# Attention bias read from DRAM head by head, mask added on GpSimd, and a reordered setup

**Profile.** One profiled execution on the slowest core, in us unless ns is written; L12 is line 12 of the kernel. 1 busy time (PEld: TensorE's weight loads), 2 busy tenths in 40 slices (PEclk: granted clock), 3 DMA queues, 4 the chain that ended last, 5 costly groups with the idle time before them and its releaser, 6 DMA issues.

```text
span 1716.1 us, 29312 instructions
## 1 busy us (share of the span) xinstructions
PE 1598.7 (93%) x9328; PEld 1143.7 (67%) x9328; DVE 1301.8 (76%) x3768; ACT 867.4 (51%) x2428; POOL 178.7 (10%) x149
## 2 busy tenths in 40 slices
PE   3797999999999999999999999999999999999975
PEld 2574777677766776677766776677766776665653
DVE  4795677878777877877777877778777878777753
ACT  1314455546465545646456545645457454566640
POOL 2002010110002000110002000110011100010000
PEclk8797999999999999999999999999999999999987
DMA  7870000000000000000000000000000000000000
GB/s 193 124 146 13 1 4 5 2 15 4 4 4 16 1 4 6 3 17 4 4 4 16 1 5 4 5 17 4 4 4 16 1 4 5 4 4 4 4 4 6
DMA packets 24410, 29.53 MB, mean 17 GB/s; under 512 B 2814, under 2 KB 19238, under 8 KB 24262
## 3 DMA queue, kind: packets, MB, share of 16 engines
q1 hardware_dynamic: 23056, 25.96, 6.9%
q0 software_dynamic: 576, 1.71, 0.4%
q10 hardware_dynamic: 630, 0.01, 0.0%
HBM read 18.23 MB, written 9.44 MB: 16 GB/s over the span
## 4 chain that ended last, share of the span: by engine, by line
PE 83%; DVE 5%; issue 4%; ACT 3%; POOL 0%; DVEq 0%; POOLq 0%; ACTq 0%
PE ring L1544 13%; PE ring L1697 9%; PE scores L1641 9%; PE attn_out L1663 9%; PE probs_t L1651 8%; PE ring L1557 8%; PE ring L1610 6%; PE ring L1680 6%; PE ring L1713 5%; PE attn_out L1668 3%; PE ring L1619 2%; PE ring L1705 1%; ACT sb_late L1439 1%; PE ring L1595 1%; DVE sb_late L1936 1%
## 5 line engine op out<-in xcount | busy, mean ns | idle before, releaser
L1936 DVE CUSTOM_DVE_ANT_0 sb_late<-scores,sb_toeplitz,sb_null_s 128x512 f32<-128x512 f32 (+3 forms) x512 | 269.8, 547 | 98.6 <-PE scores L1641 53.7
L1439 ACT ACTIVATE sb_late<-probs_t 128x256 f32<-128x256 f32 (+3 forms) x479 | 209.4, 437 | 254.4 <-PE probs_t L1651 235.4
L1435 ACT ACTIVATE sb_late<-sb_late,sb_minus_max 128x512 f32<-128x512 f32 (+3 forms) x512 | 284.2, 557 | 89.0 <-DVE sb_minus_max L1936 85.1
L1651 PE MATMUL probs_t<-sb_ident,sb_late 128*128 128x128 f32 x1280 | 235.6, 283 | 28.5 <-ACT sb_late L1439 27.2
L1651 PEld LDWEIGHTS probs_t<-sb_ident,sb_late 128*128 128x128 f32 x1280 | 155.0, 142 | 108.4 <-issue 76.3
L1663 PE MATMUL attn_out<-sb_late,sb_values 128*64 128x256 f32 x1280 | 169.9, 395 | 3.9 <-ACT sb_late L1439 3.9
L1557 PE MATMUL ring<-sb_down_w,sb_hidT 128*128 128x256 f32 x640 | 155.4, 382 | 0.0
L1339 POOL TENSOR_TENSOR sb_qss<-sb_qss,sb_minus_half 128x16 f32<-128x16 f32 x32 | 93.3, 2914 | 494.6 <-DVE sb_qss L1904 494.6
L1557 PEld LDWEIGHTS ring<-sb_down_w,sb_hidT 128*128 128x128 f32 x640 | 115.5, 190 | 17.3 <-issue 2.1
L1610 PE MATMUL ring<-sb_wq_w,sb_xnT 128*128 128x512 f32 x256 | 123.8, 609 | 1.5 <-DVE sb_q_low L1922 1.5
L1663 PEld LDWEIGHTS attn_out<-sb_late,sb_values 128*64 128x64 f32 x1280 | 83.1, 138 | 58.8 <-issue 28.1
(11 more groups left out here) (240 smaller groups left out, 2957.4 us busy)
## 6 DMA issues: line engine op xcount, KB each, us to landing
bias_rows<-sb_xnT SPq DMA_DIRECT2D x1, 5120.0 KB, 54.0
sb_x_tok<-in_x_dram SPq DMA_DIRECT2D x8, 512.0 KB, 4.7
sb_toeplitz<-bias_rows SPq DMA_DIRECT2D x16, 256.0 KB, 5.1
out_dram<-sb_late SPq DMA_DIRECT2D x32, 128.0 KB, 1.7
sb_stage<-in_L_cond_w_gate_dram SPq DMA_DIRECT2D x2, 512.0 KB, 6.1
sb_wq_w<-in_L_cond_Wq_dram SPq DMA_DIRECT2D x1, 1024.0 KB
sb_wout_w<-in_L_cond_Wout_dram SPq DMA_DIRECT2D x8, 128.0 KB
sb_down_w<-in_L_cond_w_down_dram POOLq DMA_DIRECT2D x1, 1024.0 KB, 11.7
```

Source lines behind the costliest of these rows:

```text
L1435: act.activation(prob[:, n % 3, 0:width], prob[:, n % 3, 0:width], ACT.Exp, scale=-1.0, bias=minus_max[:, n:n + 1], accum_out=row_sum[:, n ...
L1439: copy_probs(act, q, n, lambda out, in_: act.activation(out, in_, ACT.Copy))
L1651: mm = pe.transpose(probs_t[:, j * P:(j + 1) * P], prob[:, n % 3, j * P:(j + 1) * P], ident[:, :])
L1936: dve.tensor_tensor_reduce(prob[:, n % 3, 0:width], scores[n % 2][:, 0:width], toeplitz[:, h, SEQ - width:SEQ], -1.0, null_s[:, t % 2, 1, ...
```

**Timings so far.**

- median of 3 runs: 1714.31 us (1712.42 to 1716.41)
- profiled execution, time / span: 1718.08 / 1716.1 us
- busy, share of the span: TensorE 93%, its weight loads 67%, VectorE 76%, ScalarE 51%, GpSimd 10%
- mean granted TensorE clock: 0.966
- chain that ended last: TensorE 83%, VectorE 5%, issue 4%, ScalarE 3%; line L1641 (scores) 9%
- bias rows to DRAM: one transfer of 5120 KB, 54.0 us to landing
- shifted bias from DRAM: 16 transfers of 256 KB, median 5.1 us to landing
- store of an output tile: 32 transfers of 128 KB, median 1.7 us to landing
- load of x: 8 transfers of 512 KB, median 4.7 us to landing

**Task.**

```python
q = l2norm(q) * q_scale
k = l2norm(k) * k_scale
sim = jnp.einsum('bhid,bjd->bhij', q, k) * SCALE
h = silu(ln(pos @ w0 + b0, g0)); h = silu(ln(h @ w1 + b1, g1)); h = h @ w2 + b2
bias = jnp.transpose(h[i[:, None] - i[None, :] + n - 1], (2, 0, 1))
sim = sim + concatenate([null_bias, bias], axis=-1)
sim = jnp.where(causal, neg, sim)
sim = jnp.where(m, sim, neg)          # m: the mask of each key, one row per batch element
attn = jax.nn.softmax(sim, axis=-1)
out = jnp.einsum('bhij,bjd->bhid', attn, v)
```

**Patch.**

`toeplitz` is gone. A new step BL, once per slot, reads the shifted bias of that head and width from DRAM into one of four buffers (issued by SyncE when the slot four back has been read), and then GpSimd adds the mask, which VectorE has spread over 128 partitions as bf16 once per element. The scores have three products. VectorE waits for BL ahead of each slot. The setup is reordered: the down weights are transposed and multiplied there instead of in the first section, the null row is prepared early, the bias rows are computed on 128 partitions (each head 8 times) and stored by 8 transfers, and semaphores of loads are split. In the first section, steps 5 to 8 of the weight quantisation run on GpSimd. The order of all instructions is new, since the table of wanted times is.

```diff
-        "MK": "V.9", ...
+        "MK": "V.45", "BL": f"D.35 G{.12 + .29 * w}", ...
-        "S": f"T{(.5, .56, .78, 1.02)[min(2 * i // H, TT - 1)]}", ...
+        "S": f"T{(.4, .43, .58, .77)[min(2 * i // H, TT - 1)]}", ...
-        "WF": f"V{2 * F4H_TIMES[i % F4H]}", "WT": "T.45", "WTr": "A.53", "WD": "T.44", "WDr": "A.53", "WM": "T1.75", "WMr": "A.5",
+        "WF": f"G{F4G_TIMES[i % F4H]}" if i % F4H in F4G else f"V{2 * F4H_TIMES[i % F4H]}", "WT": "T.45", "WTr": "A.53",
+BIAS_SLOTS = 4
+F4G = (5, 6, 7, 8)
+F4G_TIMES = (0, 0, 0, 0, 0, 3.5, 3.5, 3.5, 3.5)
...
-        "S": [("QTr", 2 * n // GRP), ("MK", 0)] + ...
-        "M": [("S", n // 2)] + back("T", n, 3, SLOTS), "X": [("M", n)],
+        "BL": back("M", n, BIAS_SLOTS, SLOTS) + ([("MK", 0)] if n == 0 else []),
+        "S": [("QTr", 2 * n // GRP)] + ...
+        "M": [("S", n // 2), ("BL", n)] + back("T", n, 3, SLOTS), "X": [("M", n)],
...
-    return 0 if a == b == "T" else 200 if a == "T" else 260 if b == "T" else 130
+    return 3500 if (a, b) == ("D", "G") else 0 if a == b == "T" else 200 if a == "T" else 260 if b == "T" else 130
...
-        toeplitz = sb("toeplitz", [P, H, SEQ])
-        mask_one = sb("mask_one", [P, P], BF16)
+        bias = sb("bias", [P, BIAS_SLOTS, SEQ])
+        mask_add = sb("mask_add", [P, 2, SEQ], BF16)
...
# setup, SyncE
                     sp.wait_ge(rows_ready, 1)
-                    sp.dma_start(bias_rows[:, :, :], rows[:, :].unsqueeze(1).broadcast_to([H, P, SEQ + P]))\
-                      .then_inc(rows_stored, 16)
+                    for r in range(COPIES):
+                        sp.dma_start(bias_rows[:, r * H:(r + 1) * H, :],
+                                     rows[r * H:(r + 1) * H, :].unsqueeze(1).broadcast_to([H, H, SEQ + P]))\
+                          .then_inc(rows_stored, 16)
# setup, TensorE
+                    pe.wait_ge(ffn0_ready, 1)
+                    down_transposes(1)
+                    down_products(0)
+                    for g in range(2, NX // WGRP):
+                        down_transposes(g)
+                        down_products(g - 1)
+                    down_products(NX // WGRP - 1)
+                    pe.wait_ge(down_copied, NX // WGRP)
+                    pos_transposes(1)
...
# sections, SyncE
-                if sec.first:
-                    sp.wait_ge(rows_stored, 16)
-                    for h in range(H):
-                        src = bass.AP(tensor=bias_rows.tensor, offset=h * P * (SEQ + P) + P - 1,
-                                      ap=[[SEQ + P - 1, P], [1, SEQ]])
-                        sp.dma_start(toeplitz[:, h, :], src).then_inc(ld_toeplitz, 16)
+            def load_bias(sec, q, n):
+                t, h = n // H, n % H
+                width = (t + 1) * P
+                if q == 0 and n == 0:
+                    sp.wait_ge(rows_stored, 16 * COPIES)
+                if q > 0 or n >= BIAS_SLOTS:
+                    sp.wait_ge(s_freed, done1(q * SLOTS, n - BIAS_SLOTS))
+                src = bass.AP(tensor=bias_rows.tensor, offset=h * P * (SEQ + P) + P - 1 + SEQ - width,
+                              ap=[[SEQ + P - 1, P], [1, width]])
+                sp.dma_start(bias[:, n % BIAS_SLOTS, 0:width], src).then_inc(bias_loaded[n % BIAS_SLOTS], 16)
# sections, GpSimd
+            def mask_bias(sec, q, n):
+                width = (n // H + 1) * P
+                slot = bias[:, n % BIAS_SLOTS, 0:width]
+                if n == 0:
+                    pool.wait_ge(mask_ready, done(q, 0))
+                pool.wait_ge(bias_loaded[n % BIAS_SLOTS], 16 * done(q * (SLOTS // BIAS_SLOTS), n // BIAS_SLOTS))
+                pool.tensor_tensor(slot, slot, mask_add[:, q % 2, 0:width], ALU.add).then_inc(bias_ready, 1)
+            def weights_quantised(sec, q, i):
+                quantise_weights(pool, i)
# sections, TensorE
-                products = [(mask_one[:, :], mask_row), (q_high[buf][:, j, :].bitcast(F32R), k_high[:, :].bitcast(F32R)),
+                products = [(q_high[buf][:, j, :].bitcast(F32R), k_high[:, :].bitcast(F32R)),
                             (q_high[buf][:, j, :].bitcast(F32R), k_low[:, :].bitcast(F32R)),
                             (q_low[buf][:, j, :].bitcast(F32R), k_high[:, :].bitcast(F32R))]
# sections, VectorE
             def mask_rows(sec, q, _):
-                dve.wait_ge(mask_loaded, q * 32 + 32)
-                for row in (0, DH):
-                    last = dve.tensor_scalar(mask_row[row:row + 1, :], mask_u8[row:row + 1, :], -MASKED, MASKED, ALU.mult,
-                                             ALU.add)
-                last.then_inc(mask_ready, 1)
+                dve.wait_ge(mask_loaded, 16 * done(q, 0))
+                dve.tensor_scalar(mask_add[:, q % 2, :], mask_u8[:, :], -MASKED, MASKED, ALU.mult, ALU.add)\
+                   .then_inc(mask_ready, 1)
             def biased_scores(sec, q, n):
-                if n == 0:
-                    dve.wait_ge(ld_toeplitz, 16 * H)
+                dve.wait_ge(bias_ready, done(q * SLOTS, n))
                 dve.tensor_tensor_reduce(prob[:, n % 3, 0:width], scores[n % 2][:, 0:width],
-                                         toeplitz[:, h, SEQ - width:SEQ], -1.0, null_s[:, t % 2, 1, h:h + 1],
+                                         bias[:, n % BIAS_SLOTS, 0:width], -1.0, null_s[:, t % 2, 1, h:h + 1],
                                          ALU.add, ALU.min, minus_max[:, n:n + 1]).then_inc(s_freed, 1)
```

More of the change, by code:

```diff
@@ L121, in offset @@
 def offset(kind, i):
+    if kind == "BL":
+        return 1 if i < BIAS_SLOTS else 0
     if kind in A_KINDS or kind in HEAD_KINDS and (kind[0] != "Q" or i < (2 if kind in ("Q", "Qc", "QT", "QTr") else 1)):
@@ L248 @@
[L248 to L256, removed]
@@ new lines @@
+        "KTr": (52860,),
+        "KV": (-190713, -502743,),
+        "KVr": (-291442, -13596,),
+        "KX": (-69888,),
+        "LN": (-186803,),
+        "LNX": (62981,),
+        "LX": (-203451,),
+        "MK": (43823,),
+        "NT": (255390, -496741,),
+        "NTr": (199922, 43282,),
+        "Q": (70103, -291583,),
+        "QT": (-468960, 255695,),
+        "QTr": (-177734, 149792,),
+        "Qc": (-447245, -175910,),
+        "Qe": (26787,),
+        "Qr": (597171,),
+        "Qs": (-287658,),
@@ new lines @@
+        "RT": (-429402,),
+        "RTr": (-683154,),
+        "RW": (-680725,),
+        "WF": (-122554, -274669, -266058, -303421, -382982, 24220, 19634, -324377, -330183, -623264, -368639, -41607,
+               -174276, -294366, -281885, -246094, -107498, -470244, -67719, -193965, -180832, -440242, -243549,
+               -92951, -682536, 155623, -19172,),
+        "WT": (-113738, 588017, 98821, -508078, -16309, 5456, 242448, 478514, -502885, -9025, 465555,),
+        "WTr": (-493026, 200936, -506234, -266085, -33481, -57100, -58549, 296522, -216673, 205191, -160905,),
@@ new lines @@
+        "XB": (-393301,),
+        "XT": (-41471, -660984,),
+        "XTr": (-271977, -453341,),
+    },
+    {
[11 rows of a table added]
+        "DNr": (-402034, -188335, 6585,),
[12 rows of a table added]
+        "HTr": (-216994, -54833, -2314, 52715, 53597, -206386,),
+        "KEEP": (-84857, 6375, -12965, 143186,),
+        "KN": (-18044,),
+        "KT": (-98275,),
+        "KTr": (-143676,),
+        "KV": (101887, -303943,),
+        "KVr": (-298379, -25194,),
+        "KX": (30457,),
+        "LN": (94367,),
+        "LN2": (-419316, -153924, -201854,),
+        "LNX": (83131,),
[11 rows of a table added]
+        "NTr": (-239879, -13840,),
+        "OE": (-296778, -103596, -160990, -200086, -146591, -191849, -20904, -111981, -172946, -163450, -227712,
+               -221107, 148487, -412529, 165337,),
+        "PV": (-391470, -165038, -103832, -27030, -199677, -404389, -30303, -146496, -175427, -210794, 52034, -99717,
+               -468042, -50253, -186362,),
+        "Q": (-46515, -411499, -446189, 4069, -41852, -14562, 3401, -439218,),
+        "QT": (42142, -241536, -305954, -304190, 64429, -108580, 57007, 124819,),
+        "QTr": (148041, -272053, -167280, -177794, -203771, 53838, -301385, -147355,),
+        "Qc": (9331, -161324, -218195, -73890, -327227, -315064, -100544, -185140,),
+        "Qe": (-172613, -149681, -204889, 44473,),
+        "Qr": (-164932, -301911, -55875, 34273,),
+        "Qs": (-224218, -164996, 37059, 47793,),
+        "RB": (-147187, -407707, -152217, -144881, -158015, -51475, -17335, -333176, -22036, 1219, 32509, -35700,
+               93196, -176206, -20501,),
+        "RT": (-41547,),
+        "RTr": (-4697,),
[21 rows of a table added]
+        "WNr": (-205548, -47338, -264558,),
+        "WO": (-319962, -217415, -14699,),
+        "WOr": (-316901, -94381, -200659,),
[11 rows of a table added]
+        "XQr": (-279701, -189531, -422786,),
+        "XT": (-452594, -30882,),
+        "XTr": (-23023, -212204,),
+    },
@@ new lines @@
+    {
[11 rows of a table added]
+        "DNr": (-38645, -62981, 112274, -509474,),
```

(185 more changed lines are left out.)

345 lines of the change are left out of this document (99 added, 246 removed), and 398 rows, old and new, of tables (WANTED, w).

**Estimate beforehand.** The prediction took the kernel to be bound by TensorE where the change acts, busy 200.69 of 205 us in a steady element. Its terms summed as 1714 - 39 - 8 + 36 = 1703 us, range 1665 to 1745.

**Effect.** The edit cost 5.4% of the run time.

| | before | after |
|---|---|---|
| median | 1714.03 us (4 runs) | 1806.04 us (1804.97 to 1812.19) |
| ratio | | 1.0544 (1.0526 to 1.0562) |
| span of the profiled execution | 1716.1 us | 1804.0 us |

A forecast was written before the change was run, and what follows sets the result against it.

The forecast's parts named there:

- The product that was removed: Score products: the mask product, one of four sharing about 154 us of chain, was to save about 39 us of TensorE's path.
- the sign: Whole kernel: slightly faster, with faster by over 0.2% given 0.56, within 0.2% 0.08 and slower 0.36.
- the prediction's own sum: Whole kernel: 1714 - 39 (mask product) - 8 (setup) + 36 (additions) = 1703 us.
- The setup: Setup and first section: down-weight transposes and products move into TensorE's idle setup time, a gain of 8 us.
- The additions: GpSimd mask additions: 65 us per element, delaying VectorE by 20 us, of which 5 reach TensorE, 36 us in all.
- The feared rival: Score pipeline: port waits and the four-buffer round trip stall it 10 us per element, ending at 1740 us; slower overall 0.36.

**Why the prediction was wrong.**

**The main cause of the 92 us is the port of SBUF, shared by VectorE and GpSimd, that GpSimd's additions hold while VectorE needs it: 54 us.** With the additions cut to 8 columns and all else kept, the kernel took 1751.7 us, 54 us less than the changed kernel's 1806.0; with a power of 1.08 us in place of each addition of 0.89 us on average, so with GpSimd busier than in the changed kernel, it took 1753.2 us. VectorE's busy time was 1399 us with the additions and 1296 us in both other kernels, for the same instructions. The trace shows how: a VectorE addition of 4 columns with two SBUF inputs, 0.16 us otherwise, lasted until GpSimd's addition was over. The Trainium skill, page "SBUF — State Buffer", section "SBUF: two separate sides", calls the port pair that the two engines share an exclusive lock: a GpSimd instruction, or a VectorE instruction with two SBUF inputs or in a fast mode that uses two ports, has it for the whole instruction if it starts first, and the other waits. The ends of the additions agree with it to 0.1 us (a GpSimd addition ended at 550.65 us and the VectorE instruction beside it at 550.69 in the kernel before, 617.51 and 617.53 us after). The powers do not: they read SBUF too, but VectorE instructions with two SBUF inputs ran beside them in their usual 0.16 us, and here the measurement decides.

**The product that was removed: sized about four times too large.** The prediction divided the chain's share of the score line, 154 us, by the four products and took 39 us. The kernel before without the product took 1706.4 us against 1716.5 us: 10 us. TensorE's busy time fell by only 14.7 us. The line's share of the chain is time in which some score product ran, and the mask's product, busy for 80.2 us by itself, was largely covered by the others. This step turned the sign: with 10 in place of 39 us the prediction's own sum is 1732 us, which is slower. In the changed order the product was worth more: taking it out there, with the loads and additions of only 8 columns put in, took the kernel from 1774.0 to 1751.7 us. With 22 us the sum is 1720 us, still slower.

**The setup: wrong in direction.** The prediction gave the down-weight products, moved into TensorE's idle time in the setup, a gain of 8 us. Setup and first section together lost 22 us, and moving the stores behind the setup block and the quantisation back to VectorE brought all of it back (1782.2 us; the first copy of the values, just ahead of the first attention, at 153.5 us, against 175.8 us with the change and 153.8 us before). The prediction looked at TensorE's idle time and at what filled it, and left out two things in the diff: one store had become eight, whose issue held SyncE for 21.7 us inside a block that every engine waits for, and the quantisation on GpSimd runs over VectorE's work in the first section. The idle time was filled as foreseen (TensorE busy 27.50 us in the first 43 us, against 13.81), but TensorE's busy time in the next 43 us fell from 34.31 to 17.12 us:

```profile
43.00:86.00 43.00, 34.31 (x144) 23.58 (x144) 32.37 (x63) 14.04 (x25) 4.25 (x2) 0.76 0.86 124
```
```profile
0.00:43.00 43.00, 27.50 (x116) 22.51 (x117) 24.46 (x72) 14.79 (x23) 7.66 (x19) 0.99 0.75 210
43.00:86.00 43.00, 17.12 (x58) 10.93 (x57) 16.55 (x31) 2.54 (x4) 6.65 (x2) 0.58 0.77 156
```

The first row is of the kernel before, the other two of the changed one; behind the stretch and its length stand the busy us (and instructions) of TensorE, its weight loads, VectorE, ScalarE and GpSimd, the granted clock, and the share and rate of the DMA. With both parts undone the setup block did end 8 us earlier than before (VectorE's first instruction behind it at 54.97 against 63.04 us), and still the first attention began no sooner. In that kernel VectorE was busy for 40.9 of the 43 us from 86 to 129 us and TensorE for 30.2, so TensorE's idle time was not the limit there.

**The additions: the mechanism was right, the amount that reaches the end was too small.** The prediction had GpSimd at 90 us per element and it was 76.85 us. Its price of 3.2 ns a column came from an addition of 3.25 us that had itself been held up by a VectorE multiplication; with no such instruction ahead of it the same addition took 2.37 us, 2.3 ns a column. The prediction had 20 us of waits on VectorE, and VectorE's busy time rose by 14 us per element. But it let 5 us per element reach TensorE, 36 us in all (8 elements would give 40), and it was 54 us. The share was nearer to a half of the waits than to a quarter. A likely reason, not tested, is that an order fixed at build time has no other work to put in the place of a held instruction.

**What was left out: the order.** The prediction put the new order of the instructions at nothing. The kernel with the changed setup and order, but the bias path of before, took 1774.0 us. Taking off the 22 us of the start leaves about 35 us over the kernel before. By the spans of the profiled executions, the change adds up as 1716.1 - 10.6 (product) + 53.8 (additions) + 22.1 (start) + 22.6 (rest) = 1804.0 us. The rest is worked out as what is left, on the assumption that the parts add up, and holds the new order, the loads and the short remainder of the additions. They do not add up exactly, since the product was worth 10 us in the old order and the exchange for loads and short additions 22 us in the new one; 35 us with the product and 23 us without it are two readings of the same price. The loads are no large part of it: without them the kernel was 9 us slower, not faster. Which displacement in the new order costs the time stays open; the traces show TensorE waiting for ScalarE and VectorE for 42.9 us from the second to the eighth section in the kernel with the old bias path, against 24.8 us before, and no single wait that carries it.

**The feared rival: its two halves fell out differently.** The prediction's way to a slower kernel was that waits for the port and the round trip of the four buffers (free, load, add, read) stall the scores by 10 us per element, with 1740 us at the end. From the second to the eighth copy of the values, an element took 204.1 us in place of 195.3, 9 us more. The port was right. The round trip was not: loads of 64 to 256 KB landed 1.9 to 2.7 us after issue, and a kernel with the same additions from a tensor kept in SBUF took 1815.6 us.

**What to carry to other kernels.**

Before work goes to GpSimd, count the VectorE instructions that read two SBUF tensors, and those of one SBUF input such as the normalisations (6.54 against 1.39 us for four of them beside GpSimd's quantisation), not only the busy times: 448 us of additions on a GpSimd that had been 10% busy cost 54 us here, and the kernel with 544 us of powers in their place took as long, within 2 us, as the one with additions of 8 columns. A line's share of the chain divided by its products is no price for one product where the products overlap (39 us by that count, 10 us measured); taking the product out of the kernel before is a cheap test of it. When a setup block joins all engines, look at how long the DMA issues in it hold their queue (21.7 us here). When the order of the instructions changes with the rest, measure the order by itself too: it cost some 20 to 35 us here.

**What was not expected of the hardware.**

- Eight stores of 640 KB, each a row of 2.5 KB from 16 partitions written 16 times over, took 21.7 us to issue on one queue, 2.7 us each; the one store of 5120 KB from 16 partitions took 0.64 us to issue. The eight landed after 13.4 us each by the median, the single one after 54.0 us.
- A GpSimd power of 16 columns takes 2.9 us, yet VectorE instructions with two SBUF inputs run beside it in 0.16 us. The time of a GpSimd instruction does not say how long it holds the port.
- VectorE holds GpSimd up as well. The same GpSimd addition of 1024 columns took 3.26 us in the kernel before and 2.37 us in the changed one (medians of 8), with the same shapes and types. In the kernel before, each of the eight began while VectorE ran an instruction with two SBUF inputs. In the changed kernel six of the eight began beside a VectorE reduction with one SBUF input, and neither took longer (the reduction 1.21 us, the addition 2.37 us). The addition that began at 547.40 us in the kernel before had this multiplication ahead of it, which ran for another 1.05 us:

```profile
547.23 1.22 DVE L1914 TENSOR_TENSOR sb_qn<-sb_qn,sb_qss 128x1024 f32<-128x1024 f32 x1
```

- 512 loads, 84 MB in rows of 0.5 to 2 KB, raised the mean busy share of the DMA engines to 0.21 in an element, and cost no time that the experiments can show.
